# High parts of keys, queries and shifts made on VectorE instead of ScalarE, with a new order of steps

**Trace summary.** How to read it: one execution, slowest core, us unless ns; L and a number is a source line. 1 busy time by engine, 2 the same in 40 slices (tenths; PEclk the granted TensorE clock), 3 DMA queues, 4 the chain that set the end, 5 groups by cost and what they waited for, 6 DMA issues and landing times.

```text
span 2309.7 us, 27632 instructions
## 1 busy us (share of the span) xinstructions
PE 2017.4 (87%) x8784; PEld 926.5 (40%) x8784; DVE 1554.9 (67%) x2384; ACT 1648.1 (71%) x1742; POOL 619.6 (27%) x508
## 2 busy tenths in 40 slices
PE   6778889898898988677799899899898998999999
PEld 2223333343433333233344444444444443444456
DVE  5666666666656566676777877877777778776443
ACT  3356566565666566578789898988898888889932
POOL 1202222222231313111124133232231331422335
PEclk8678989898989899878899999999999999999999
DMA  4211332333232423121145254344453452544656
GB/s 132 73 62 51 102 105 83 106 96 107 83 123 79 125 69 94 32 66 43 39 146 177 78 173 130 117 147 127 132 166 96 137 172 84 178 118 141 180 163 204
DMA packets 153485, 262.03 MB, mean 113 GB/s; under 512 B 14912, under 2 KB 48576, under 8 KB 153344
## 3 DMA queue, kind: packets, MB, share of 16 engines
q1 hardware_dynamic: 152048, 259.07, 36.8%
q10 hardware_dynamic: 1296, 1.20, 0.2%
HBM read 241.73 MB, written 21.89 MB: 114 GB/s over the span
## 4 chain that ended last, share of the span: by engine, by line
PE 62%; DVE 18%; ACT 10%; issue 8%; DMA 1%; POOL 1%; SPq 0%; DVEq 0%; ACTq 0%; POOLq 0%
PE ps L864 13%; PE ps L791 9%; PE ps L854 8%; PE ps L762 8%; DVE mx L1166 7%; PE ps L856 6%; PE ps L855 6%; PE ps L732 5%; DVE sil L1269 2%; ACT pr L956 2%; DVE pr L1195 2%; ACT sil L1027 2%; PE ps L775 1%; ACT pr L962 1%; ACT L886 1%
## 5 line engine op out<-in xcount | busy, mean ns | idle before, releaser
L1166 DVE TENSOR_REDUCE mx<-ps 128x2 f32<-128x1024 f32 x512 | 625.6, 1222 | 304.4 <-PE ps L762 300.8
L639 POOL TENSOR_TENSOR sil<-sil,wbr 128x512 f32<-128x512 f32 x384 | 488.3, 1293 | 649.8 <-ACT sil L1027 355.6
L854 PE MATMUL ps<-hhi,wl 128*128 128x512 f32 x832 | 488.7, 587 | 56.8 <-DVE kst L1147 23.1
L864 PE MATMUL ps<-sil,wl 128*128 128x512 f32 x832 | 455.9, 630 | 2.3 <-DVE sil L1269 0.8
L1269 DVE TENSOR_TENSOR sil<-sil,ps 128x512 f32<-128x512 f32 x416 | 284.3, 683 | 204.4 <-PE ps L856 200.5
L954 ACT ACTIVATE pr<-ps 128x1024 f32<-128x1024 f32 x256 | 262.0, 1023 | 223.5 <-PE ps L768 222.5
L762 PE MATMUL ps<-kst,qst 32*128 32x512 f32 x1024 | 278.2, 537 | 158.2 <-DVE mx L1166 64.9
L1027 ACT ACTIVATE sil<-ps 128x512 f32<-128x512 f32 x416 | 248.9, 599 | 152.6 <-PE ps L856 144.2
L856 PE MATMUL ps<-hhi,wl 128*128 128x512 f32 x832 | 337.4, 406 | 0.0
L855 PE MATMUL ps<-hlo,wl 128*128 128x512 f32 x832 | 336.1, 404 | 0.0
L1195 DVE SCALAR_TENSOR_TENSOR pr<-pr,ps 128x1024 f32<-128x1024 f32 x256 | 310.1, 1211 | 29.1 <-ACT pr L956 28.8
(11 more groups left out here) (161 smaller groups left out, 1641.7 us busy)
## 6 DMA issues: line engine op xcount, KB each, us to landing
wl<-wsc SPq DMA_DIRECT2D x416, 320.0 KB, 3.0
wbr<-w_rows SPq DMA_DIRECT2D x320, 256.0 KB, 3.7
wsc<-sil SPq DMA_DIRECT2D x52, 256.0 KB, 3.6
sil<-in_ffg SPq DMA_DIRECT2D x13, 256.0 KB, 3.2
wsc<-in_ffd SPq DMA_DIRECT2D x13, 256.0 KB, 4.0
sil<-in_ffu SPq DMA_DIRECT2D x13, 256.0 KB, 3.7
pr<-in_xT SPq DMA_DIRECT2D x8, 256.0 KB, 2.6
xa<-in_xT SPq DMA_DIRECT2D x8, 256.0 KB, 3.3
```

What stands on the lines that cost most here:

```text
L639: nc.gpsimd.tensor_tensor(v, v, wbr[:, e % WBR, :], ALU.mult).then_inc(S["t_r"], 1)
L854: mm(m, w[0], hhi[:, p % 2, :], start=True, stop=False)
L864: mm(ps[:, B_ACC, :], wl[:, n % RING, 4, :].bitcast(F32), sil[:, sil_slot(n), :], start=(c == 0), stop=(c == CHUNKS[layer(p)] - 1)).then_i ...
L1166: ve.tensor_reduce(mx[:, n // PAIRS % 2, q, j:j + 2], ps[:, B_S:B_S + 2, :], AX.X, ALU.max).then_inc(S["s_red"], 1)
```

**Old kernel.**

| what | value |
| --- | --- |
| median of 3 runs | 2308.83 us (2304.63 to 2309.16) |
| the profiled execution's own time, and its span | 2311.57 us, 2309.7 us |
| PE busy | 2017.4 us (87%) |
| PE weight loads busy | 926.5 us (40%) |
| DVE busy | 1554.9 us (67%) |
| ACT busy | 1648.1 us (71%) |
| POOL busy | 619.6 us (27%) |
| chain that ended last | PE 62%, DVE 18%, ACT 10%, issue 8% |

**Task.**

```python
for l in (0, 1):
    h = layernorm(x) * (1 + ca) + sa
    q, k, v = split(h @ Wqkv)                # 16 heads of 8 channels
    s = q @ k.T * scale                      # 512 x 512 for each head
    # layer 0: softmax; layer 1: m = s - max(s)
    #   w = 1 / (1 - m * (1 - 0.5 * m * (1 - m / 3))), divided by its sum
    x = x + ga * proj(w @ v)
    h = layernorm(x) * (1 + cb) + sb
    # layer 0: 8 experts of 256, 2 per token; layer 1: 32 experts of 128,
    # 4 per token, and a shared expert of 512
    x = x + gb * sum(weight_e * down_e(silu(gate_e(h)) * up_e(h)))
```

**Change tried.** The three copies `k_hi`, `q_hi` and `shift_hi` multiply a PSUM bank by a column of zeros and ones and round it. They go from ACT's program to DVE's, as `tensor_scalar` with the same operands and semaphores. The order tables change as well: in layer 0 keys and queries are put earlier, each strips step has a position of its own, and the expert chunks are divided 4, 4, 4, 4; the high parts are put right ahead of the low parts.

```diff
-PLAN = [{"k": -0.35, "q": -0.2, "score": 0.24, "score_step": 0.092, "shift": 0.5, "pv": 3.421, ...
+PLAN = [{"k": -0.62, "q": -0.474, "set0": 0.24, "set1": 0.332, "set2": 0.424, "set3": 0.516, "set4": 0.608, "set5":
+         0.7, "set6": 0.792, "set7": 0.876, "shift": 0.7, "pv": 3.421, ...
-        {"k": -0.607, "q": -0.5, "score": -0.4, "score_step": 0.115, "shift": 0.5, ... "route5": 0.92,
+        {"k": -0.607, "q": -0.5, "set0": -0.4, "set1": -0.285, "set2": -0.17, "set3": -0.055, "set4": 0.06, "set5":
+         0.175, "set6": 0.29, "set7": 0.405, "shift": 0.7, ... "route5": 0.896,
-        {"score": 0.04, "score_step": 0.127},
-        {"gate": 0.252, "gate_step": 0.044, "up": 0.619, "up_step": 0.128, "weigh": 2.271, "down": 2.969},
+        {"score": 0.008, "score_step": 0.134},
+        {"gate": 0.252, "gate_step": 0.044, "up": 0.649, "up_step": 0.128, "weigh": 2.271, "down": 2.969},
-SPLIT = [(4, 5, 4, 3), (10, 10, 9, 7)]
+SPLIT = [(4, 4, 4, 4), (10, 10, 9, 7)]
 def strips_at(g, u):
-    z = PLAN[(g - LEAD) // HALF] if g - LEAD >= NG else PLAN[2]
-    return w + d * (z["score"] + z["score_step"] * u)
+    if g - LEAD < NG:
+        return w + d * (PLAN[2]["score"] + PLAN[2]["score_step"] * u)
+    return w + d * PLAN[(g - LEAD) // HALF]["set%d" % u] if u < PAIRS else strips_at(g, u - 1) + 1.8
 def program():
-        put(a + 1.1, "k_hi", g)
+        put(a + 1.9, "k_hi", g)
         put(a + 2.0, "k_lo", g)
-        put(a + 1.1, "q_hi", g)
+        put(a + 1.9, "q_hi", g)
         put(a + 2.0, "q_lo", g)
-        put(a + 1.5, "shift_hi", g)
+        put(a + 2.2, "shift_hi", g)
         put(a + 2.3, "shift_lo", g)
...
-                elif kind == "k_hi":
-                    act.wait_ge(S["k_mm"], n + 1)
-                    wait(act, "k_r", n)
-                    nc.scalar.activation(hit[:, 0, :], shared("k_mm", n), ACT.Copy, scale=cst[:, C_LOK:C_LOK + 1])\
-                        .then_inc(S["k_t"], 1)
+                elif kind == "k_hi":
+                    dve.wait_ge(S["k_mm"], n + 1)
+                    wait(dve, "k_r", n)
+                    ve.tensor_scalar(hit[:, 0, :], shared("k_mm", n), cst[:, C_LOK:C_LOK + 1], None, ALU.mult)\
+                        .then_inc(S["k_t"], 1)
```

More of the change, by code:

```diff
@@ L133, in window @@
     return LEN0 * HALF + GAP + LEN1 * (GROUPS + 1 - HALF) + 8.0 + LENT * (w - GROUPS - 1), LENT
[L138 to L146, removed]
-        {"score": 0.04, "score_step": 0.127},
-        {"gate": 0.252, "gate_step": 0.044, "up": 0.619, "up_step": 0.128, "weigh": 2.271, "down": 2.969},
+PLAN = [{"k": -0.62, "q": -0.474, "set0": 0.24, "set1": 0.332, "set2": 0.424, "set3": 0.516, "set4": 0.608, "set5":
+         0.7, "set6": 0.792, "set7": 0.876, "shift": 0.7, "pv": 3.421, "out": 1.112, "out_tr": 1.159, "v":
+         0.057, "a_tr": 0.2, "proj": 0.3, "mean": 0.433, "var": 0.586, "route": 0.754, "route_exp2": 1.25,
+         "route5": 1.29, "w_tr": 1.4, "gate": 0.01, "gate_step": 0.032, "up": 0.6, "up_step": 0.182,
+         "weigh": 3.0, "down": 2.8},
+        {"k": -0.607, "q": -0.5, "set0": -0.4, "set1": -0.285, "set2": -0.17, "set3": -0.055, "set4": 0.06, "set5":
+         0.175, "set6": 0.29, "set7": 0.405, "shift": 0.7, "ln": 0.493, "ln_step": 0.128, "pv": 4.8, "out":
+         0.963, "out_tr": 0.9, "v": 0.204, "a_tr": 0.103, "proj": 0.126, "mean": 0.317, "var": 0.514,
+         "route": 0.66, "route5": 0.896, "w_tr": 1.042, "mean0": -3.675, "var0": -3.356, "gate": 0.01,
+         "gate_step": 0.038, "up": 0.356, "up_step": 0.064, "weigh": 1.24, "down": 4.373},
+        {"score": 0.008, "score_step": 0.134},
+        {"gate": 0.252, "gate_step": 0.044, "up": 0.649, "up_step": 0.128, "weigh": 2.271, "down": 2.969},
@@ L1161, in emit @@
                         .then_inc(S["v_r"], 1)
+                elif kind == "k_hi":
[3 more added lines that the diff above has]
+                        .then_inc(S["k_t"], 1)
+                elif kind == "q_hi":
+                    dve.wait_ge(S["q_mm"], n + 1)
+                    wait(dve, "q_r", n)
+                    ve.tensor_scalar(hit[:, 1, :], shared("q_mm", n), cst[:, C_LOQ:C_LOQ + 1], None, ALU.mult)\
+                        .then_inc(S["q_t"], 1)
+                elif kind == "shift_hi":
+                    dve.wait_ge(S["sh_mm"], n + 1)
+                    wait(dve, "sh_q", n)
+                    ve.tensor_scalar(shr[:, :], shared("shift_tr", n), cst[:, C_LOS:C_LOS + 1], None, ALU.mult)\
+                        .then_inc(S["sh_t"], 1)
                 elif kind == "highest":
```

**Forecast.** TensorE was taken to set the pace; 64 groups times 0.35 us won on ScalarE's queue, less 64 times 0.2 us of longer holds, made about 10 us less: 2299 us, from 2265 to 2328.

**After the run.** New time over old: 1.0215, so slower.

The changed kernel takes 2357.99 us (median of 4 runs, 2356.63 to 2366.95); the kernel before took 2308.99 us in the runs beside it. The ratio is 1.0215, with a 95% interval of 1.0191 to 1.0239: it is slower by 2.15%, about 49 us, and lies outside the predicted range.

The account below looks back on a forecast made before the run.

Parts of the forecast that it names:

- TensorE sets the pace, and neither other engine becomes the bound: Both layers: TensorE busy 178 and 185 of 200 us; VectorE and ScalarE about 29.5 us each of layer 1's 37 us group.
- Some 0.2 us a group of longer holds: Shared PSUM banks: both key parts on VectorE lengthen holds, charged as 64 times 0.2 us lost.
- 0.35 us a group won on ScalarE's queue: Scalar work on layer 1's chain: a lighter queue helps 0.3 to 0.6 us a group, summed as 64 times 0.35 us.
- The looser order wins back most: New order: earlier key products and looser strip spacing should win back most of the longer bank hold, up to 0.69 us.
- crowded window of the experts' chunks: Layer 0, where maxima chain TensorE to VectorE: spreading the expert's chunks evenly removes a crowded window; no size given.
- The other side: Key and query holds each lengthen by 0.69 us, a third absorbed, about 0.3 us a group net: 2328 us; slower 0.35.

**Why the prediction was wrong.**

The main cause: the change costs 57 to 60 us in layer 1 and wins 15 to 19 us in layer 0; another 5.9 us are lost ahead of both. Layer 1 loses because the moved copies (of keys, queries and shifts) and the new order (shifts ahead of the query product) both make TensorE wait for VectorE's queue, and because TensorE's clock falls behind these waits. Putting the copies of layer 1 back on ScalarE took the kernel from 2358.0 to 2321.1 us; putting back the order of layer 1 as well gave 2301.1 us. The order alone, with the copies left on VectorE, gave 2328.4 us. Layer 1 (from the last result of layer 0 to the last of all) took 1149.0 us before, 1208.8 us after, and 1152.0 us with both undone. Of the 59.8 us, 30.4 us are TensorE's idle time and 29.4 us its products taking longer.

- **"TensorE sets the pace, and neither other engine becomes the bound": right as a sum, misleading as a rule.** About 29.5 us of a 37 us group were foreseen for VectorE and ScalarE each (the rows give 30.4 us, a small slip); between 1500 and 1700 us of the changed kernel they were busy for 154.1 and 159.4 of 200 us, 77% and 80%, so neither is the bound. But the share says nothing of the stretch between key product and shifts, where VectorE had no pause before the change either (1519.3 to 1524.0 us in the group looked at). What is added to it there, TensorE waits for.

- **"Some 0.2 us a group of longer holds": this step failed, and it is the main one.** The sum charged 0.2 us a group for holding the shared banks longer, though one copy alone was put at 0.69 us, and trusted the new order to win back the rest. Measured, the gate product behind the keys waited 1.62 us in place of 0.82 us, 24 times in layer 1. That is 0.80 us more, all of the copy's 0.74 us and a little on top. With both key parts made earlier in VectorE's queue, ahead of a maximum, this wait left the list, but the one for the shifts grew from 14.3 to 49.0 us, and TensorE's idle time in layer 1 was 116.1 us in place of 117.7: that place in the queue was not free either.

- **"0.35 us a group won on ScalarE's queue": this step failed too.** All of TensorE's direct waits for ScalarE in layer 1 were 6.0 us before (4.8 of them for SiLU results) and 5.9 us after. That is less than the 8 us that 0.35 us in each of these 24 groups make, and hardly any of it was won. In layer 1 ScalarE's time was mostly spent where TensorE did not need it.

- **"The looser order wins back most": wrong for layer 1.** The strips of layer 1 stand where they stood, and so do its key products; what moves are the shift steps, ahead of the query product, and the last routing step. With the copies on ScalarE in both cases, this order cost 20.0 us. TensorE waited 14.2 us for the shift columns, where the kernel before had 0.2 us, and its mean clock was 0.98 in place of 0.99. The routing step was not tried alone.

- **The clock was left out.** With the same products in layer 1, TensorE was busy 1091.1 us in place of 1061.7. In one group looked at, after 1.61 us of idle time for the keys and 0.56 us for the shifts, the granted clock was 0.50 (1.2 GHz), and the query product took 1.93 us in place of 1.02; of the 24 groups 13 had such a fall. The mean of 0.97 over 1208.8 us makes 2 x 0.03 x 1208.8, about 73 us at half clock, against about 23 us before (2 x 0.01 x 1149.0). With products of constants written by TensorE while it would wait for the keys, no such fall came, and layer 1 got 12.2 us shorter although TensorE had 96 product records more. The Trainium skill, in "TensorE: Matmul & The Clock Gate", Part 1: The HAM clock gate, states that the gate goes by how busy TensorE has been lately and knows these two levels; this case's traces agree, with 0.50 and 1.00 as the only levels and 0.50 after idle time. The Trainium skill, same page, section Terms, puts the penalty at half of the time at the low level: by that the 50 us more at half clock would cost an estimated 25 us, and the trace has 29.4 us more of busy time.

- **Layer 0: right in sign, and for another reason.** With both edits of layer 1 undone the kernel is 0.36% faster than before (0.25% to 0.48%), 2301.1 us, so a gain outside layer 1 is real. It was forecast from a crowded window of the experts' chunks. The trace of the changed kernel shows TensorE idle 23.8 us more there, and busy 42.6 us less, at a clock of 0.96 in place of 0.90. The gain goes with the clock, and not with fewer waits. Which of the edits in layer 0 (the earlier keys and queries, the even chunks, the copies) keeps the clock up was not tried.

- **The other side was seen, but priced too low.** The way to a slower kernel was named as a full 0.69 us more on each key and query hold, a third of it absorbed, "about 0.3 us a group net", which gave 2328 us. These terms do not make 0.3: two holds of 0.69 us less a third are 0.92 us, less the 0.35 us won 0.57 us, or about 2345 us. The copies alone, in the old order, gave 2328.4 us, but that agreement is luck: the loss was all in layer 1, with layer 0's gain against it. The cost of the new order and that of the clock were missing.

**What to carry to other kernels.**

Before work is moved to an engine that is less busy, find the stretches in which the engine that sets the pace waits for the new owner, and count the moved time there at its full length: the average share of a stretch of several hundred microseconds hides them. Reordering within the new owner's queue may then only move the wait, as it did here, where that queue had no pause between two points of need. Price TensorE's idle time with the slower products behind it, and read the clock by stretch on both sides, since here it went with all of a gain and was about half of a loss.

**What the runs showed of the hardware.**

- Idle times of 1.61 and 0.57 us close together brought the clock down in 13 of 24 groups; either of the two without the other never did, and one of 1.96 us did in 9 of 25. These are the waits of TensorE in layer 1, and after how many of them the granted clock fell to 0.50 within 4.5 us, counted in the traces:

| kernel | wait for the keys | wait for the shifts | falls |
| --- | --- | --- | --- |
| before, and with both edits of layer 1 undone | 24 of 0.82 us | none over 0.3 us | 0 |
| old order, copies on VectorE | 24 of 1.61 us | none over 0.3 us | 0 |
| new order, copies on ScalarE | 24 of 0.82 us | 25 of 0.57 us | 4 |
| the change | 24 of 1.62 us | 25 of 0.57 us | 13 |
| the change, key parts first on VectorE | none over 0.3 us | 25 of 1.96 us | 9 |
| the change, first wait filled with products | filled | 25 of 0.57 us | 0 |

  Why some groups of the same kernel had the fall and others not is open. The wait of 3.3 us that each sample has once in every kernel was followed by a fall in 5 of 6 cases in the kernel before. Filling the wait for the keys with useless products raised layer 1's mean clock from 0.97 to 0.99.
- In layer 0 more idle time went with a higher clock (157.0 us idle at 0.96 after, 133.2 us at 0.90 before). So the sum of the idle time does not by itself give the clock.
- A copy of 128x512 out of PSUM with a scale by a column takes 0.743 us on VectorE and 0.687 us on ScalarE. VectorE's `tensor_scalar` with two columns from one SBUF tile to another takes 0.546 us. The Trainium skill, "VectorE: DVE Perf Modes", Why PSUM operands drop a tier, says that a PSUM operand holds fp32 work at the basic rate; the rows agree in direction, though the two instructions also differ in their columns and in the type they write. Ahead of the runs I had estimated 0.69 us for the copy; over 192 copies the 0.05 us make 10 us of VectorE time.
